# First attention of a hybrid model: the next pair's projections placed in the steps of query tiles 2, 3 and 4 instead of 0, 1 and 2

### Which function is being tuned?

```python
x = x + attn(_layernorm(x))      # x: (4, 1024, 128); Wq, Wk, Wv: (128, 1024); Wo: (1024, 128)
q, k, v = split_heads(x @ Wq), split_heads(x @ Wk), split_heads(x @ Wv)
scores = einsum('bhid,bhjd->bhij', q / sqrt(64), k)
scores = where(causal, -max, scores)
out = einsum('bhij,bhjd->bhid', softmax(scores), v)
out @ Wo + bo
...
```

### What does the change do?

The steps that hold the projections of the next pair are 2, 3 and 4 in place of 0, 1 and 2, on TensorE and on VectorE alike; the order of the ring follows. Nothing is added or left out.

```diff
+A_NEXT = 2
...
 def a_ring(ahead):
     entries = []
     for i in range(8):
         entries += [("scores", i, g) for g in range(i // 4 + 1)]
-        if ahead and i < 3:
-            entries.append(("project", i, 0))
+        if ahead and A_NEXT <= i < A_NEXT + 3:
+            entries.append(("project", i - A_NEXT, 0))
...
             if i < 8:
                 scores(i)
-            if ahead and i < 3:
-                wait_slot(("project", i, 0))
-                if i == 0:
+            w = i - A_NEXT
+            if ahead and 0 <= w < 3:
+                wait_slot(("project", w, 0))
+                if w == 0:
                     pe.wait_ge(sm["w_copied"], p * 2 + 4)
-                if i < 2:
-                    project(i, slot_banks(("project", i, 0)))
+                if w < 2:
+                    project(w, slot_banks(("project", w, 0)))
                 else:
-                    project_values(p + 1, slot_banks(("project", i, 0)))
+                    project_values(p + 1, slot_banks(("project", w, 0)))
...
             if i < 8:
                 maxima(i)
-            if ahead and i < 2:
-                upper(i, slot_banks(("project", i, 0)))
-                lower(p + 1, i, 1 - parity, slot_banks(("project", i, 0)))
-            if ahead and i == 2:
-                values(slot_banks(("project", i, 0)))
+            w = i - A_NEXT
+            if ahead and 0 <= w < 2:
+                upper(w, slot_banks(("project", w, 0)))
+                lower(p + 1, w, 1 - parity, slot_banks(("project", w, 0)))
+            if ahead and w == 2:
+                values(slot_banks(("project", w, 0)))
```

### Where does the old version spend its time?

One profiled execution on the slowest core, in us unless ns is written; L12 is line 12 of the kernel. 1 busy time (PEld: TensorE's weight loads), 2 busy tenths in 40 slices (PEclk: granted clock), 3 DMA queues, 4 the chain that ended last, 5 costly groups with the idle time before them and its releaser, 6 DMA issues.

```text
span 3338.6 us, 53856 instructions
## 1 busy us (share of the span) xinstructions
PE 2682.9 (80%) x18688; PEld 1565.8 (47%) x18688; DVE 2205.2 (66%) x4845; ACT 1602.5 (48%) x2894; POOL 714.8 (21%) x918
## 2 busy tenths in 40 slices
PE   7998999899989986659868366667676888888888
PEld 4666666566656665625437222223232542323325
DVE  5664565456545645367863389999999787777745
ACT  4765566476736652312104153434353336666662
POOL 1000000000000006720127523222312212322220
PEclk9999999899989996879979678888887889999999
DMA  5000000000000001300003100000000260101000
GB/s 168 1 0 2 1 0 0 2 2 0 1 2 1 0 13 60 85 12 1 0 10 90 47 0 0 0 0 0 0 0 0 94 214 2 52 2 52 2 2 26
DMA packets 70399, 79.03 MB, mean 24 GB/s; under 512 B 9005, under 2 KB 47068, under 8 KB 70192
## 3 DMA queue, kind: packets, MB, share of 16 engines
q1 hardware_dynamic: 62000, 62.72, 5.8%
q0 software_dynamic: 8192, 13.67, 1.5%
HBM read 43.58 MB, written 35.52 MB: 24 GB/s over the span
## 4 chain that ended last, share of the span: by engine, by line
PE 22%; DVE 17%; issue 14%; POOL 8%; ACT 2%; POOLq 0%; DMA 0%; DVEq 0%; SPq 0%; ACTq 0%
DVE Wqkv L1953 5%; POOL arena L812 4%; PE ps L1829 3%; PE ps L962 3%; POOL slots_in L798 3%; PE ps L1121 3%; DVE W L1641 3%; DVE W L1627 2%; PE ps L1801 2%; PE ps L953 1%; DVE W L1636 1%; PE ps L1790 1%; PE ps L1130 1%; PE ps L1794 1%; DVE W L1581 1%
## 5 line engine op out<-in xcount | busy, mean ns | idle before, releaser
L432 DVE CUSTOM_DVE_ANT_0 arena<-ps,causal 128x512 f32<-128x512 f32 (+3 forms) x512 | 282.5, 589 | 327.4 <-PE ps L247 327.1
L356 ACT ACTIVATE arena<-ps 128x512 f32<-128x512 f32 (+1 forms) x640 | 334.3, 548 | 310.5 <-PE ps L260 309.2
L369 ACT ACTIVATE arena<-arena 128x640 f32<-128x640 f32 (+7 forms) x512 | 394.1, 770 | 36.2 <-DVE arena L432 32.7
L1953 DVE TENSOR_REDUCE Wqkv<-ps 128x2 f32<-128x1024 f32 (+3 forms) x384 | 353.1, 953 | 86.8 <-PE ps L1794 81.4
L260 PE MATMUL ps<-ident,arena 128*128 128x128 f32 x2304 | 345.9, 282 | 46.6 <-ACT arena L369 44.6
L1909 ACT ACTIVATE arena<-ps 128x1024 f32<-128x1024 f32 (+3 forms) x384 | 302.4, 809 | 162.5 <-PE ps L1801 158.8
L281 PE MATMUL ps<-arena,rope 128*64 128x128 f32 x4608 | 336.3, 281 | 0.0
L260 PEld LDWEIGHTS ps<-ident,arena 128*128 128x128 f32 x2304 | 250.0, 141 | 166.5 <-issue 142.9
L1636 DVE TENSOR_TENSOR_SCAN W<-arena,W 128x1024 f32<-128x1024 f32 x128 | 303.9, 2415 | 3.9
L1456 PE MATMUL ps<-W,ident 128*128 128x512 f32 x512 | 278.7, 695 | 0.0
L281 PEld LDWEIGHTS ps<-arena,rope 128*64 128x64 f32 x4608 | 243.6, 136 | 64.0 <-issue 53.2
(11 more groups left out here) (262 smaller groups left out, 4514.4 us busy)
## 6 DMA issues: line engine op xcount, KB each, us to landing
arena<-q_dram SPq DMA_DIRECT2D x4, 2048.0 KB, 9.6
arena<-k_dram SPq DMA_DIRECT2D x4, 2048.0 KB, 15.1
q_dram<-arena SPq DMA_DIRECT2D x24, 256.0 KB, 3.7
k_dram<-arena SPq DMA_DIRECT2D x24, 256.0 KB, 3.9
arena<-slots_in SPq DMA_DIRECT2D x8, 640.0 KB, 4.7
slots_out<-arena SPq DMA_DIRECT2D x8, 640.0 KB, 3.8
slots_in<-select SPq DMA_DIRECT2D x4, 640.0 KB, 6.3
X<-in_x_dram SPq DMA_DIRECT2D x4, 512.0 KB, 4.2
```

Of the source, the lines that this page charges most:

```text
L356: nc.scalar.activation(k.probT[:, n % 2, b0 * P:(b0 + nb) * P], k.ps[:, 4 + m % 2, 0:nb * P], ACT.Copy)\
L369: nc.scalar.activation(k.prob[:, i % 2, h, 0:w], k.prob[:, i % 2, h, 0:w], ACT.Exp, bias=k.neg_max[:, i % 2, h:h + 1], scale=-1.0, accum_o ...
L432: ins = nc.vector.tensor_tensor_reduce(k.prob[:, i % 2, h, 512 * g:512 * g + w], k.ps[:, banks[h], 0:w], k.causal[:, first:first + w], 1.0 ...
L1953: nc.vector.tensor_reduce(k.least[:, g, a, i % 4, c, :], k.ps[:, 2 * (m % 3):2 * (m % 3) + 2, 0:search_width(i, c)], AX_X, ALU.min)\
```

### How fast was the old version?

| what | value |
|---|---|
| median of 3 runs | 3335.92 us |
| profiled execution | 3340.34 us, span 3338.6 us |
| TensorE matmuls (PE) | 2682.9 us busy, 80% |
| VectorE (DVE) | 2205.2 us busy, 66% |
| ScalarE (ACT) | 1602.5 us busy, 48% |
| GpSimd (POOL) | 714.8 us busy, 21% |
| PE in 40 slices | 7998999899989986659868366667676888888888 |
| granted TensorE clock in 40 slices | 9999999899989996879979678888887889999999 |

### Did it help?

The edit cost 0.91% of the run time.

The changed kernel took 3368.49 us (median of 4 runs, 3364.29 to 3370.52) against 3336.52 us before (median of 4 runs): a ratio of 1.0091, 95% interval 1.0079 to 1.0104, about 32 us slower. The profiled execution took 3364.29 us, with a span of 3362.5 us.

A forecast was written before the change was run, and what follows sets the result against it. TensorE was taken to set the pace of the first attention. Per pair 2.7 us new, 1.5 gone, 0.3 lost: plus 1.5 us; 28 pairs give 42 us, first pairs perhaps 4 us; forecast 3380 us, 3354 to 3402.

The forecast's parts named there:

- The main cause: First attention, steps 3 and 4: VectorE empties PSUM slots late, so TensorE waits about 1.1, 0.6 and 1.0 us, 2.7 us new.
- What the change gives back: Steps 3, 4 and 5: the moved projections cover TensorE's pauses for ScalarE's exponential, 1.47 us of a pair at most.
- What steps 0 and 1 lose without their projections: From a pair's first scores to those of tile 2: about 0.3 us lost, judged from the last pair, which has no projections.
- The reason given for the wait before the values: Step 4: about 1.0 us, since VectorE reaches the first chunk's two maxima of 0.69 us only after the keys.
- The first pair of a batch: Early steps have no older tiles to work on: adds perhaps 1 us each, 4 us in all.
- The count: 28 pairs, 7 in each of 4 batches, each 1.5 us longer, give 42 us.
- Its rival on the other side: VectorE empties slots early enough, no waits arise, covered pauses give 41 us back: 3295 us; chance of faster 0.08.

### Why was the prediction right about the direction and near in size, and where its steps missed?

**The main cause, forecast: right.** TensorE reaches a PSUM slot again before VectorE has emptied it. The three projections now stand in three steps in a row with little other work, and in each middle pair (neither the first nor the last of its batch) TensorE waits 1.02 us for the slot of the queries, 0.58 us for that of the keys and 0.99 us before the values. The forecast was 1.1, 0.6 and 1.0 us, from two emptying passes of 2.5 us against 1.7 us of other work. With the second pass over queries and keys replaced by a short one (0.48 us in place of 1.28), the first wait fell to 0.22 us, the second went, a pair took 0.95 us less and the kernel 3332.86 in place of 3368.49 us. The 0.58 us, which the forecast added as a cost of their own, were none: without them the wait before the values grew from 0.99 to 1.60 us. So the long emptying of queries and keys costs about 1 us of a pair, 0.80 us of it in the first wait, and the order of the slots the other 1.6 us.

**What the change gives back: right.** The three pauses for ScalarE's exponential, 0.83, 0.20 and 0.44 us, are covered: TensorE's wait for exponentials in the transposes falls from 42.8 to 8.1 us in the attention. With the values' projection alone put into step 3, where its slot is free, the 0.83 us pause went with no new wait and the kernel took 3304.81 us, 32 us less. So the idea of covering pauses works, and what spoils it here is the slots.

**What steps 0 and 1 lose without their projections: right.** About 0.3 us was forecast; from the first scores to those of tile 2 a pair takes 7.44 us (517.22 to 524.66), before 7.18 (10.82 less two projections of 1.82), so 0.26 us.

**The reason given for the wait before the values: wrong in part.** The prediction laid the wait before the values' projection to VectorE reaching the maxima of tile 4 late, after the keys. In the changed kernel the key pass does end right before the maxima start, at 534.2 us. But with the values' projection alone in step 4, and no keys near it, VectorE stood idle until the chunk came, TensorE still waited 1.59 us at the same place and the kernel was slower, 3352.02 us; with the short key pass it waited 1.60 us. The wait is set by the ring, the two slots that scores and projections take in turn: the projection takes the slot of the first chunk of tile 4, whose two maxima take 1.3 us, and only a short chunk stands between. The order alone would cost more than the 0.99 us seen; the wait of 0.58 us for the key slot, just ahead, had already used up part of it. That the forecast of 1.0 us met the 0.99 us is luck in that respect.

**The first pair of a batch: wrong in sign.** The prediction added 1 us for each, since it has no older tiles to work on. It overlooked that in the kernel before the same lack made that pair's projections wait up to 2.15 and 1.29 us for their slots; in the later steps they wait 1.02 and 0.88 us. TensorE's clock has a part in it too: behind the waits of the kernel before it was granted at 0.61 to 0.71 (means of 5 us) for some 10 us in three batches of four. The first pair got 1.5 to 2.3 us shorter, -8.3 us in four batches; changed in that pair alone, the kernel took 3325.39 us, 11.5 us less.

**The count: wrong.** The prediction took 28 pairs with a loss of 1.5 us; there are 24 middle pairs, since the first of a batch is different and the last projects nothing, and each gets 1.35 us longer. The sum from the traces is 32.4 - 8.3 + 4.9 = 29.0 us, where the 4.9 us are three pairs at a lower clock that the prediction did not have. Its terms add up to 46 us, it forecast 44 us, and 32 us were measured. Its rival on the other side, 41 us less, left out the 0.3 us that it had itself counted as lost in each pair; with them it would have been 33 us less. That the sum came this near is in part luck, as the lower clock, which it left out, made up for some of the gain in the first pairs.

### What carries over to other kernels?

Work moved into a pause must be priced with the buffer that it takes: add up what the engine has to do until it wants that buffer back, and compare it with how long the other engine needs to empty it. In a ring of two slots look at the entry two before as well, which may be a long one with only a short one behind it. Move one piece at a time: here the values' projection moved one step on (32 us less) and the whole move made in the first pair only (11.5 us less) each gain alone, while the three pieces close together in every pair lose 32 us. No run has the two gains together.

### What did the runs show that was not expected?

In the changed kernel three of the 24 middle pairs took 37.2 in place of 35.6 us. Windows of one of them (stretch; length, PE busy and instructions, granted clock, DMA share, GB/s):

```profile
706.00:708.00 2.00, 2.00 (x21) 1.00 0.00 0
708.00:710.00 2.00, 0.53 (x8) 1.00 0.02 4
710.00:712.00 2.00, 1.90 (x11) 0.64 0.00 0
712.00:713.50 1.50, 1.50 (x9) 0.50 0.04 11
713.50:715.00 1.50, 1.50 (x16) 0.84 0.00 0
715.00:717.00 2.00, 2.00 (x26) 1.00 0.00 0
```

After the waits of 0.58 and 0.99 us, which left TensorE busy for 0.53 of the 2 us from 708 to 710 us, the granted clock fell to its lower level (1.2 in place of 2.4 GHz), and the values' projection took 3.37 in place of 2.05 us; 1.65 us were lost in the pair. The Trainium skill, page "TensorE: Matmul & The Clock Gate", section "Part 1: The HAM clock gate", says that "the default state is throttled, and activity releases the throttle"; this trace agrees, at 0.50 in one stretch and 1.00 from 715 us on. The other 21 middle pairs have the same waits without the drop, and in the profiles of the two runs with 1.59 or 1.60 us ahead of the values' projection the middle pairs kept an even length. What decides between a drop and none stays open.

Two passes of VectorE over 512 columns each, both `TENSOR_SCALAR`, took 1.29 us from PSUM in float32 and 0.48 us between bf16 tiles in SBUF. The Trainium skill, page "VectorE: DVE Perf Modes", section "Why PSUM operands drop a tier", says that "any PSUM operand caps you at 2×_1P max (and 1× for fp32)", that is, at VectorE's slower modes; these rows agree, though the place and the type of the input differ together here, and no run parts the two.
